# A hybrid layer on one core: gated mixers in two buffer sets, delta preparation in two parts, a new instruction order

## The chip, the core and the metric

The kernel runs on one core of one Trainium2 chip. Five engines have each a queue of their own: TensorE (PE) multiplies, VectorE (DVE) and ScalarE (ACT) compute on SBUF and PSUM, GpSimd (POOL) computes on SBUF and issues the indirect transfers, and SyncE (SP) issues the other transfers. They meet through semaphores. The metric is device time in microseconds, the median of several runs. A profile is taken of one execution, and its span goes from the first to the last instruction.

## The reference, cut

```
x: 2048 tokens x 128                          (the two MoE layers share their weights)
x = x + gated(layernorm(x));  x = x + moe(layernorm(x))
x = x + delta(layernorm(x));  x = x + moe(layernorm(x))

gated:  q = silu(x Wq); v = x Wv; log_f = log_sigmoid(x Wk + delta); k = 1 - exp(log_f)
        per token, 2 heads of 64:  S = S * exp(log_f)[:, None] + k[:, None] v[None];  o = q S
        o = rmsnorm(o * sigmoid(x G1 G2)) * norm_w;  return o Wo
delta:  q, k, v = silu(causal conv of 4 taps(x W))   4 heads of 32, one stream of 2048
        chunks of 32: att = inverse of a unit triangular matrix, u = att v, w = att (k beta)
        chunk after chunk: u' = u - w S;  o = q S + local u';  S = S + k^T u'
        fir_s, fir_l = causal filters of 3 and 31 taps on v
        hid = gelu([x, fir_s, fir_l, o] W_fuse1 + b);  weights p of four paths = f(hid W_fuse2 + b)
        return rmsnorm(p0 fir_s + p1 fir_l + p2 o + p3 v) W_o
moe:    16 experts 128 -> 256 -> 128, top 2 of softmax(x Wr + br), gelu;  return x + weighted sum
```

## The kernel before

The 2048 tokens are four blocks of 512 (four tiles of 128). Each block goes through the same stages: `gated`, then a MoE (`route` and `expert`), then delta preparation (`pre`, with the filters `taps` on VectorE and `fir` on ScalarE and GpSimd), then `scan`, then a second MoE and the store. Two things tie a block to the one before: the gated state (one chain of 16 small steps, L1511 to L1520) and the delta state (`scan`, L1650 to L1662). `route` finds the top two experts and the row of each token in a table of 23 tiles; `expert` turns six groups of tiles (L950), multiplies them up (L963) and down (L973) with a gelu between (L664), and at its end POOL gathers the rows back (L567), for which VectorE waits at the stage's last step (L1417) before it adds them. MoE m is that of gated block m for m below 4, and of delta block m - 4 from 4 on.

`pre` is long: norm, transposes, a convolution of four tiles that alternate between two banks (L1089 to L1097), the norms of q and k, four transposes, products of chunks (L1123), a substitution of 14 rounds on VectorE (L1616 to L1628), a solve on TensorE (L1136, five passes with ScalarE copies) and a last transpose with its copy (L807). `scan` has a body of 16 steps of two halves, each TensorE, VectorE, TensorE, VectorE (L1185, L1654, L1204, L1661), and a tail: copies, the fused gate network (`hidden`, L1172), its softmax, the mix, a norm, and the output product, added to X at L1724. In steps 8 to 12 of the body TensorE also transposes the filters' results (L1196) and multiplies half of the hidden layer into the bank D0.

Eight PSUM banks: F0 and F1 for the MoE, G0 and G1_ for `gated`, D0 to D2 and STATE for `scan`; `pre` uses D1 and D2 for block 0 and G0 and G1_ after that (L240). In SBUF there are two sets of delta buffers, used in turn; `gated` lives in views of the odd set (L171 to L190). So preparation 1 waits for the last gated block (L1080, L742, L1561), and each gated block waits for the last add of the one before (L989).

The order of the instructions is written out by hand, and it is the same list for every engine. Each stage is a generator that yields between its steps; `STEP_AT` gives each step an offset, `STARTS` gives each pass a start, all steps of all stages are sorted by start plus offset, and each engine issues its part of every step in that order (`in_order`). The numbers set the order alone; waiting is done by semaphores. An engine that waits holds up everything behind it in its queue.

## Time and profile before

| | |
|---|---|
| median of 3 runs | 1098.35 us (1090.54 to 1100.17) |
| profiled execution | 1085.27 us, its span 1083.5 us |
| busy: PE / DVE / ACT / POOL | 678.2 / 464.2 / 341.0 / 325.9 us |
| mean granted clock of TensorE | 0.736 |
| read from and written to HBM | 37.39 and 20.32 MB |

Shares of the span are averages over stages with different limits, so the span is read by stretches: from the last add of a gated block (L1547) or of a delta block (L1724) to the first step of a scan (L1654). Busy time is the time in which at least one instruction of that engine runs. The granted clock is a mean over a stretch, as a part of full speed; TensorE has two levels, 1.2 and 2.4 GHz, and 0.75 says that it had each for half of the time.

### The profile page before, as it was taken

What the parts mean: (1) busy time and instruction counts of PE and PEld (TensorE: products, weight loads), DVE (VectorE), ACT (ScalarE), POOL (GpSimd) and SP (SyncE); (2) the same over time, 40 slices, a digit from 0 to 9 for tenths busy, and PEclk for the clock granted to TensorE, in tenths of its full rate; (3) what the DMA queues carried; (4) which work ended last, traced back from release to release, by engine and by line L of the source; (5) the groups of instructions that cost most, each with busy time, mean ns of one, the idle gap of its engine ahead of it and who ended that gap; (6) DMA issues with size and microseconds to landing.
All of it is one profiled execution on the core that took longest, in us unless ns stands there. A gap on an engine that the chain in (4) does not pass through costs nothing. (4 is left out here: it accounts for less than half of the span.)

```text
span 1083.5 us, 17489 instructions
## 1 busy us (share of the span) xinstructions
PE 678.2 (63%) x6842; PEld 541.5 (50%) x6842; DVE 464.2 (43%) x1475; ACT 341.0 (31%) x783; POOL 325.9 (30%) x291
## 2 busy tenths in 40 slices
PE   2466594667747699455765898237888057972372
PEld 1353583457635477343664765234667045761262
DVE  2445433542855523353353323954245664232310
ACT  1313331343433222311463433331245230340041
POOL 4002103303384100431356107453033742004202
PEclk9555696777766589767886995665998565995597
DMA  8400411220010310104114100001310003211231
GB/s 224 126 1 12 134 38 37 72 74 19 21 38 15 113 38 11 47 19 115 42 38 135 47 28 21 10 2 40 88 38 31 27 12 99 65 38 29 78 95 56
DMA packets 95361, 58.83 MB, mean 54 GB/s; under 512 B 8384, under 2 KB 92720, under 8 KB 95280
## 3 DMA queue, kind: packets, MB, share of 16 engines
q1 hardware_dynamic: 87024, 47.23, 14.9%
q0 software_dynamic: 4096, 8.40, 2.7%
q10 hardware_dynamic: 4160, 2.10, 0.8%
q8 instruction: 54, 0.88, 0.3%
q14 instruction: 27, 0.22, 0.1%
HBM read 37.39 MB, written 20.32 MB: 53 GB/s over the span
## 5 line engine op out<-in xcount | busy, mean ns | idle before, releaser
L596 POOL TENSOR_TENSOR R<-R 128x512 f32<-128x512 f32 x88 | 117.0, 1330 | 131.9 <-ACT R L821 125.6
L664 ACT ACTIVATE h<-bank,b1c 128x128 f32<-128x128 f32 x256 | 73.1, 368 | 151.5 <-PE bank L963 151.4
L567 POOL DMA_INDIRECT got<-slot_outs,slot x64 | 64.3, 1004 | 142.3 <-issue 142.0
L963 PE MATMUL bank<-xsT,W 128*128 128x128 f32 x512 | 87.9, 325 | 20.8 <-DVE xsT L1412 17.7
L1412 DVE COPY xsT<-bank 128x512 f32<-128x512 f32 (+1 forms) x48 | 32.1, 668 | 156.1 <-PE bank L950 156.0
L963 PEld LDWEIGHTS bank<-xsT,W 128*128 128x128 f32 x512 | 77.2, 230 | 30.0 <-DVE xsT L1412 22.1
L553 POOL DMA_INDIRECT slot_rows<-xn_moe,slot x64 | 62.9, 983 | 89.1 <-DVE slot L1368 72.1
L895 PE MATMUL bank<-ident,R 128*128 128x128 f32 x112 | 25.6, 372 | 101.1 <-DVE R L1721 73.2
L973 PE MATMUL bank<-W,h 128*128 128x128 f32 x512 | 84.2, 304 | 0.0
L973 PEld LDWEIGHTS bank<-W,h 128*128 128x128 f32 x512 | 72.7, 211 | 4.8 <-issue 1.8
L950 PE MATMUL bank<-ident,xs 128*128 128x128 f32 x184 | 36.0, 327 | 58.2 <-ACT h L664 38.0
L895 PEld LDWEIGHTS bank<-ident,R 128*128 128x128 f32 x112 | 17.2, 188 | 106.0 <-DVE R L1721 74.0
L821 ACT ACTIVATE R<-vT,firl 128x512 f32<-128x512 f32 x84 | 59.9, 727 | 23.2 <-POOL R L596 23.2
L579 POOL TENSOR_TENSOR sdr<-sd,mhalf 128x16 f32<-128x16 f32 x8 | 24.7, 3094 | 111.7 <-DVE sd L1571 111.7
L950 PEld LDWEIGHTS bank<-ident,xs 128*128 128x128 f32 x184 | 23.7, 166 | 66.0 <-issue 54.4
L539 POOL TENSOR_TENSOR ssr<-ss,mhalf 128x8 f32<-128x8 f32 x4 | 6.6, 1660 | 162.0 <-DVE ss L1533 161.9
L672 ACT COPY os<-bank 128x512 f32<-128x512 f32 (+1 forms) x48 | 27.4, 570 | 86.0 <-PE bank L973 86.0
L1094 PE MATMUL bank<-WC,xT 128*128 128x384 f32 x128 | 51.0, 547 | 0.0
L1185 PE MATMUL bank<-Sbd,R 128*32 128x128 f32 x128 | 31.5, 336 | 26.7 <-DVE Sbd L1661 24.0
L1661 DVE TENSOR_TENSOR Sbd<-bank,same 128x128 f32<-128x128 f32 x64 | 18.6, 290 | 62.9 <-PE bank L1204 62.6
L664 ACT ACTIVATE h<-bank,b1d 128x128 f32<-128x128 f32 x112 | 32.6, 373 | 36.4 <-PE bank L963 36.3
L1654 DVE TENSOR_TENSOR R<-R,bank 32x128 f32<-32x128 f32 x64 | 18.1, 284 | 59.4 <-PE bank L1185 58.8
(293 smaller groups left out, 1432.3 us busy)
## 6 DMA issues: line engine op xcount, KB each, us to landing
WD<-in_L_ffn_W SPq DMA_DIRECT2D x112, 128.0 KB
xs<-slot_rows SPq DMA_DIRECT2D x40, 256.0 KB, 3.0
slot_outs<-os SPq DMA_DIRECT2D x40, 256.0 KB, 2.3
slot_rows<-zeros SPq DMA_DIRECT2D x2, 1472.0 KB, 14.2
W<-in_L_ffn_W ACTq DMA_DIRECT2D x4, 512.0 KB, 10.9
W<-in_L_ffn_W SPq DMA_DIRECT2D x1, 2048.0 KB, 9.5
xs<-slot_rows SPq DMA_DIRECT2D x8, 192.0 KB, 2.5
slot_outs<-os SPq DMA_DIRECT2D x8, 192.0 KB, 2.0
```

Of the source, the lines that this page charges most:

```text
L553: pool.indirect_dma_start(xs_dram[m % 2][:, :], bass.IndirectOffsetOnAxis(slot[:, m % 2, i:i + 1], 0), fn.xn[:, i // 2, :], None).then_inc ...
L567: pool.indirect_dma_start(got[:, i, :], None, os_dram[m % 2][:, :], bass.IndirectOffsetOnAxis(slot[:, m % 2, i:i + 1], 0)).then_inc(d_got, 16)
L596: pool.tensor_tensor(dst, dst, s.tap[:, j % 2, :], ALU.add).then_inc(p_tap, 1)
L664: ins = act.activation(h[:, p % 2, i % 2, j, :], tile(F0, i % 2 * HH + j), ACT.Gelu, bias=b1t[:, j:j + 1])
L821: act.activation(dst if first else s.tap[:, j % 2, :], src, ACT.Copy, scale=w[:, i:i + 1]).then_inc(s_prod, 1)
L895: mm = pe.transpose(tile(dst, t), src[:, t, :], ident[:, :])
L950: mm = pe.transpose(tile(F0, i), xs[:, g % 2, i, :], ident[:, :])
L963: mm = pe.matmul(tile(F0, i % 2 * HH + j), W1t[:, j * P:(j + 1) * P], xsT[:, i // TG % 2, i % TG, :], start=True, stop=True)
L973: mm = pe.matmul(tile(F1, t % TG), h[:, t // 2 % 2, t % 2, j, :], W2t[:, j, :], start=j == 0, stop=j == HH - 1)
L1094: pe.matmul(o[:, 0:CAT], s.xT[:, i + t * P:i + (t + 1) * P], WC[:, i, :], start=i == 0, stop=i == TAPS - 1)
L1185: pe.matmul(D1[r, 0:P], s.wT[:, n * CH:(n + 1) * CH], Sbd[:, :], start=True, stop=True, skip_group_check=True).then_inc(c_wS, 1)
L1412: dve.tensor_copy(xsT[:, g % 2, 0:n, :].rearrange("p t d -> p (t d)"), F0[:, 0:n * P]).then_inc(e_sTs, 1)
```

## The change

`gated` gets views of both sets (`GatedViews`) and two bank pairs: D1 and D2 for even blocks, G0 and G1_ for odd ones. A gated block waits for the last add of the block two before, and copies the state from the other set ahead of its chain. `pre` is divided into `front` (up to the four transposes), which uses one bank, D0, for everything, and `back` (products of chunks to the last transpose). The first two fronts and backs wait for the last adds of gated 2 and 3, whose sets and banks they take. The transposes of the filters and the first half of the hidden layer leave the scan's body; they use D2 and D1 in its tail. The addition of the two filter halves moves from step 6 to step 12 of the body. `STARTS` becomes `PASSES`: each pass has a start and a pace, by which its offsets are multiplied. In the sorted order that they give

- gated 0 to 3, MoE 0, 1 and 2, route 3, front 0, back 0 and steps 0 to 4 of front 1 stand ahead of scan 0;
- MoE 0's and MoE 1's last step on VectorE stands ahead of gated 2's steps 14 to 16 and of back 0's masks;
- MoE 3, the rest of front 1, most of `taps` 0, `taps` 1 and steps 0 to 9 of back 1 lie beside scan 0, `fir` 1 beside scans 0 and 1;
- ahead of scan 1 stand the end of back 1, steps 0 to 4 of route 4 and steps 0 to 3 of front 2; beside it the rest of front 2, MoE 4 and steps 0 to 7 of back 2;
- ahead of scan 2 stand steps 8 to 12 of back 2, route 5 and the ten steps of `taps` 2; beside it MoE 5, front 3 and `fir` 2, and in its tail steps 0 to 3 of back 3;
- ahead of scan 3 stand the rest of back 3, route 6, `taps` 3 and `fir` 3; beside it MoE 6; then route 7 and MoE 7.

The rest of the diff renames: `G0`, `G1_` and the views become `A`, `B` and `g.` names in `gated`.

```diff
--- before.py
+++ after.py
...
+        class GatedViews:
+
+            def __init__(self, b, s):
+                a1, a2, a3 = (part(b.R1, i) for i in range(3))
+                a5, a6, a7 = (part(b.R2, i) for i in range(3))
+                a8, a9 = (part(b.R3, i) for i in range(2))
+                self.xn, self.xT, self.qs = b.vB, b.vT[:, VHALO:VHALO + N], b.xTn
...
+                self.og, self.osq, self.oT = block(a6), block(a7), a8
+                self.KV = b.R4[:, :].rearrange("p (c t d) -> p c t d", c=4, d=AD)
+                self.AT = b.R5[:, :].rearrange("p (h t d) -> p h t d", h=AH, d=P)
+                self.sg, self.va = (block(part(b.R6, i)) for i in range(2))
+                self.kt = block(b.R7[:, :])
...
-        sets = [DeltaSet(i) for i in range(2)]
...
+        sets = [BlockSet(i) for i in range(2)]
+
+        gn = Norm("gla", [s.gated.xn for s in sets])
...
-        def pre_banks(k):
-
-            return (G0, G1_) if k else (D1, D2)
+        def back_banks(k):
+
+            return (D1, D2) if k == 0 else (G0, G1_)
+
+        def gated_banks(k):
+
+            return (G0, G1_) if k % 2 else (D1, D2)
...
-        FIR_AT = 8
+        FIR_AT = 14
...
-            "pre": [0, 3, 9, 14, 19, 24, 29, 33, 36, 42, 47, 51, 54.5, 58, 62, 66, 70, 74, 77, 81, 84, 88],
-            "taps": [37 + 5.1 * i for i in range(VTAPS)],
-            "fir": [34.5 + 2.1 * i for i in range(TAPS_P)],
-            "scan": [1.45 * i for i in range(2 * NC)] + [47, 50, 53, 56, 58, 62, 67, 70, 73],
+            "front": [0, 3, 9, 14, 19, 24, 29, 33, 36],
+            "back": [0, 5, 9, 12.5, 16, 20, 24, 28, 32, 35, 39, 42, 46],
+            "taps": [5.1 * i for i in range(VTAPS)],
+            "fir": [2.1 * i for i in range(TAPS_P)],
+            "scan": [1.45 * i for i in range(2 * NC)] + [48, 51, 55, 58, 61, 65, 70, 73, 76],
         }
-        PRE = [176, 344, 434, 524]
-        STARTS = {
-            "fold": [4],
-            "gated": [0, 82, 167, 252],
-            "route": [83.5, 166, 251, 336, 356, 514, 604, 694],
-            "expert": [115, 195, 280, 364, 418, 541, 631, 721],
-            "pre": PRE,
-            "taps": PRE,
-            "fir": PRE,
-            "scan": [265, 433, 523, 613],
+
+        PASSES = {
+            "fold": [(4, 1)],
+            "gated": [(8.73, 0.922), (42.94, 1.249), (93.84, 1.05), (145.27, 1.098)],
+            "route": [(85.93, 1.6), (153.49, 1.102), (185.59, 1.192), (286.66, 0.729),
+                     (388.49, 1.598), (505, 0.799), (832.5, 1.251), (1060.78, 0.451)],
+            "expert": [(116.29, 0.885), (179.7, 1.37), (256.47, 1.019), (312.94, 1.152),
+                      (426.65, 1.196), (747.76, 1.111), (1016.83, 0.93), (1379.42, 0.237)],
+            "front": [(200.38, 1.325), (285.19, 0.987), (388.09, 1.116), (749.16, 1.723)],
+            "back": [(257.35, 1.094), (350.39, 0.977), (453.93, 1.482), (813.62, 0.956)],
+            "taps": [(301.44, 0.363), (322.58, 0.309), (629.06, 0.409), (835.48, 0.574)],
+            "fir": [(254.8, 0.782), (326.77, 2.244), (736.7, 0.839), (809.62, 0.702)],
+            "scan": [(308.8, 1.048), (407.59, 1.214), (741.55, 1.115), (1010.49, 0.615)],
         }
 
         order = []
-        for name, begins in STARTS.items():
-            for k, start in enumerate(begins):
+        for name, passes in PASSES.items():
+            for k, (start, pace) in enumerate(passes):
                 for i, off in enumerate(STEP_AT[name]):
-                    order.append((start + off, name, k, i))
+                    order.append((start + pace * off, name, k, i))
...
+                for i, dst in enumerate((s.fsT, s.flT)):
+                    act.wait_ge(b_ft, at(b_ft, k, i + 1))
+                    act.copy(flat(dst), D2[:, :]).then_inc(b_fts, 1)
...
                 pe.wait_ge(gn.xn_ready, at(gn.xn_ready, k, 1))
-                turn_tiles(G0, gn.xn, a_xT)
+                if k >= 2:
+                    pe.wait_ge(a_res, at(a_res, k - 2, 1))
+                turn_tiles(A, g.xn, a_xT)
                 yield
                 if k == 0:
                     pe.wait_ge(l_a, 16 * 8)
-                else:
-                    pe.wait_ge(a_res, at(a_res, k - 1, 1))
                 pe.wait_ge(a_xTs, at(a_xTs, k, 1))
...
-            def pre(k):
+            def front(k):
                 s = sets[k % 2]
-                A, B = pre_banks(k)
                 yield
                 pe.wait_ge(dn.xn_ready, at(dn.xn_ready, k, 1))
-                if k == 1:
-                    pe.wait_ge(a_res, at(a_res, NB - 1, 1))
-                elif k:
-                    pe.wait_ge(b_UWs, at(b_UWs, k - 1, 4))
-                    pe.wait_ge(b_wTs, at(b_wTs, k - 1, 1))
-                turn_tiles(A, dn.xn, b_xT)
+                if k:
+                    pe.wait_ge(b_trs, at(b_trs, k - 1, 4))
+                turn_tiles(D0, dn.xn, b_xT)
                 yield
                 pe.wait_ge(b_xTs, at(b_xTs, k, 1))
                 if k == 0:
                     pe.wait_ge(s_copied, TAPS + 1)
-                for t in range(NT):
-                    o = (B, A)[t % 2]
-                    if t >= 2:
-                        pe.wait_ge(b_s2, at(b_s2, k, t - 1))
+                o = D0
+                for t in range(NT):
+                    if t:
+                        pe.wait_ge(b_s2, at(b_s2, k, t))
                     for i in range(TAPS):
...
                 pe.wait_ge(b_sv, at(b_sv, k, 2))
-                turn_tiles(A, s.vB, b_tr)
-                yield
-                pe.wait_ge(b_kbq, at(b_kbq, k, 1))
-                turn_tiles(B, s.kn, b_tr)
-                pe.wait_ge(b_kbq, at(b_kbq, k, 2))
-                pe.wait_ge(b_trs, at(b_trs, k, 1))
-                turn_tiles(A, s.kb, b_tr)
-                pe.wait_ge(b_kbq, at(b_kbq, k, 3))
-                pe.wait_ge(b_trs, at(b_trs, k, 2))
-                turn_tiles(B, s.qn, b_tr)
-                yield
+                turn_tiles(D0, s.vB, b_tr)
+                yield
+                for i, src in enumerate((s.kn, s.kb, s.qn)):
+                    pe.wait_ge(b_kbq, at(b_kbq, k, i + 1))
+                    pe.wait_ge(b_trs, at(b_trs, k, i + 1))
+                    turn_tiles(D0, src, b_tr)
+                yield
+
+            def back(k):
+                s = sets[k % 2]
+                A, B = back_banks(k)
                 pe.wait_ge(b_trs, at(b_trs, k, 4))
+                if k < 2:
+                    pe.wait_ge(a_res, at(a_res, NB - 2 + k, 1))
+                else:
+                    pe.wait_ge(b_UWs, at(b_UWs, k - 1, 4))
+                    pe.wait_ge(b_wTs, at(b_wTs, k - 1, 1))
                 for i in range(BH + 1):
...
-                    if n in (FIR_AT, FIR_AT + 1):
-                        i = n - FIR_AT
-                        if i == 0:
-                            pe.wait_ge(b_fl, at(b_fl, k, 1))
-                        else:
-                            pe.wait_ge(b_fts, at(b_fts, k, 1))
-                        for tt in range(NT):
-                            mm = pe.transpose(tile(D0, tt), tile((s.fs, s.flA)[i], tt), ident[:, :])
-                        mm.then_inc(b_ft, 1)
-                    if FIR_AT + 2 <= n < FIR_AT + 5:
-                        j = n - FIR_AT - 2
-                        pe.wait_ge(b_fts, at(b_fts, k, 2))
-                        hidden(j, 0, D0, (s.xTn, s.fs, s.flA)[j])
...
                 pe.wait_ge(b_ds, at(b_ds, k, 1))
                 turn_tiles(D1, s.dl, b_dT)
+                pe.wait_ge(b_fl, at(b_fl, k, 1))
                 for j in range(3):
-                    hidden(j, 1, D2, (s.xTn, s.fs, s.flA)[j])
-                yield
+                    hidden(j, 0, D2, (s.xTn, s.fs, s.flA)[j])
                 yield
                 pe.wait_ge(b_ds, at(b_ds, k, 2))
-                for half, bk in enumerate((D0, D2)):
-                    hidden(3, half, bk, s.dT).then_inc(b_hid, 1)
+                hidden(3, 0, D2, s.dT).then_inc(b_hid, 1)
+                for j in range(3):
+                    hidden(j, 1, D1, (s.xTn, s.fs, s.flA)[j])
+                hidden(3, 1, D1, s.dT).then_inc(b_hid, 1)
+                yield
+                pe.wait_ge(b_hids, at(b_hids, k, 1))
+                turn_tiles(D2, block(s.fs), b_ft)
                 yield
                 pe.wait_ge(b_hids, at(b_hids, k, 2))
                 for t in range(NT):
@@ -1229,6 +1243,8 @@
                     for m in range(HH):
                         mm = pe.matmul(o, tile(s.hid[:, m, :], t), Wf2[:, m, :], start=m == 0, stop=m == HH - 1)
                 mm.then_inc(b_lg, 1)
+                pe.wait_ge(b_fts, at(b_fts, k, 1))
+                turn_tiles(D2, block(s.flA), b_ft)
...
+                    if n == 0 and k:
+                        step(dve.tensor_copy(g.SA[:, 0, :], sets[1 - k % 2].gated.SA[:, NC, :]))
+                        settle()
...
-                step(dve.tensor_copy(SA[:, 0, :], SA[:, NC, :]))
...
                 if k >= 2:
                     dve.wait_ge(b_ds, at(b_ds, k - 2, 1))
-                elif k:
-                    dve.wait_ge(a_res, at(a_res, NB - 1, 1))
+                else:
+                    dve.wait_ge(a_res, at(a_res, NB - 2 + k, 1))
...
```

## Rows read from the trace of the kernel before

**Rows 1.** The page: busy time of TensorE, its granted clock in 40 slices.

```profile
PE 678.2 (63%) x6842; PEld 541.5 (50%) x6842; DVE 464.2 (43%) x1475; ACT 341.0 (31%) x783; POOL 325.9 (30%) x291
...
PEclk9555696777766589767886995665998565995597
```

**Rows 2.** Single lines: count, duration in ns min/median/max, first and last start.

```profile
L1547 DVE TENSOR_TENSOR X<-X,bank x4: 686/687/689, 81.4 to 453.6; 128x512 f32<-128x512 f32 x4
...
L1654 DVE TENSOR_TENSOR R<-R,bank x64: 266/283/295, 345.2 to 949.7; 32x128 f32<-32x128 f32 x64
...
L1724 DVE TENSOR_TENSOR X<-X,bank x4: 686/686/689, 464.4 to 992.5; 128x512 f32<-128x512 f32 x4
```

**Rows 3.** The timeline, five moments: start, us, engine, line, operation, tiles, idle before.

```profile
313.46 0.69 DVE L1547 TENSOR_TENSOR X<-X,bank 128x512 f32<-128x512 f32 x1 [6.14 <-PE bank L1070]
...
602.40 0.28 DVE L1654 TENSOR_TENSOR R<-R,bank 32x128 f32<-32x128 f32 x1 [4.17 <-PE bank L1185]
...
716.10 1.93 PE L1136 MATMUL bank<-R 32*32 32x64 f32 x64 [1.66 <-ACT R L790]
...
737.80 0.57 ACT L807 COPY R<-bank 128x512 f32<-128x512 f32 x1
...
1013.83 0.69 DVE L1398 TENSOR_TENSOR acc<-acc,bank 128x512 f32<-128x512 f32 x1 [2.88 <-PE bank L934]
```

**Rows 4.** Stretches: length, PE, PEld, DVE, ACT, POOL busy (instructions), clock, DMA share, GB/s.

```profile
82.00:169.00 87.00, 61.86 (x470) 50.92 (x470) 37.37 (x114) 32.85 (x78) 13.63 (x12) 0.74 0.21 63
82.00:343.00 261.00, 169.56 (x1679) 137.98 (x1679) 130.50 (x419) 95.13 (x208) 81.69 (x68) 0.72 0.16 46
116.00:166.00 50.00, 42.69 (x401) 38.36 (x400) 16.19 (x40) 19.10 (x56) 1.67 (x1) 0.86 0.27 80
169.00:190.00 21.00, 7.38 (x25) 4.71 (x25) 9.18 (x51) 1.97 (x4) 9.77 (x10) 0.55 0.09 25
343.00:465.00 122.00, 90.48 (x731) 72.55 (x731) 46.64 (x130) 35.01 (x84) 24.35 (x21) 0.76 0.17 49
465.00:602.00 137.00, 86.46 (x1046) 71.54 (x1047) 61.46 (x232) 51.96 (x125) 60.77 (x50) 0.76 0.25 73
602.00:721.00 119.00, 79.50 (x862) 59.55 (x865) 58.04 (x173) 38.69 (x83) 40.00 (x29) 0.74 0.07 20
721.00:739.00 18.00, 10.01 (x299) 8.39 (x288) 10.81 (x34) 7.69 (x16) 9.41 (x7) 0.68 0.01 2
739.00:871.00 132.00, 87.90 (x919) 67.65 (x921) 61.75 (x191) 45.60 (x102) 47.18 (x36) 0.79 0.16 46
871.00:893.00 22.00, 10.56 (x336) 8.76 (x324) 15.87 (x44) 7.49 (x15) 10.34 (x8) 0.65 0.05 14
893.00:993.00 100.00, 68.96 (x517) 54.67 (x516) 28.05 (x89) 25.03 (x67) 18.34 (x17) 0.76 0.20 60
993.00:1083.00 90.00, 36.91 (x236) 32.46 (x236) 19.37 (x78) 17.86 (x55) 16.43 (x17) 0.69 0.24 72
1020.00:1066.00 46.00, 30.50 (x207) 27.53 (x207) 4.01 (x6) 16.50 (x52) 0.00 (x0) 0.84 0.36 106
```

**Rows 5.** Groups of instructions: count | busy us, mean ns | idle before, its releaser.

```profile
L1460 DVE TENSOR_TENSOR R<-R 128x256 f32<-128x256 f32 x8 | 7.7, 958 | 0.0
...
L1094 PE MATMUL bank<-WC,xT 128*128 128x384 f32 x128 | 51.0, 547 | 0.0
...
L753 ACT ACTIVATE thB<-bank 128x388 f32<-128x388 f32 x16 | 7.8, 494 | 51.0 <-PE bank L1096 50.9
...
L1565 DVE SCALAR_TENSOR_TENSOR R<-thB,bank 128x384 f32<-128x384 f32 x16 | 8.8, 548 | 0.1
...
L664 ACT ACT_TABLE_LOAD x7 | 9.0, 1283 | 0.1
...
L567 POOL DMA_INDIRECT got<-slot_outs,slot x64 | 64.3, 1004 | 142.3 <-issue 142.0 <-ACT R L821 0.3
...
L1642 DVE SCALAR_TENSOR_TENSOR R<-vT,firl,R 128x512 f32<-128x512 f32 x36 | 32.0, 890 | 0.1
```

241 lines of the change are left out of this document (121 added, 120 removed).

## The prediction

> **What bounds the kernel now.** I read the page first: TensorE is busy 678.2 of 1083.5 us, no engine above 63%, and the granted clock is a mixture all along the span [rows 1]. So no engine is the bound; order and waiting are. Next the stages. The three lines of [rows 2] give the first and the last time at which a block leaves the gated mixer, starts its delta scan and leaves it; [rows 3] gives the times in between that I use. Gated blocks leave at 82, 169, 314 and 454 us, because all four use the banks G0, G1_ and the odd set. The four scans start at 345, 602, 739 and 893 us and the last ends at 993. The last MoE takes the rest. Third, the stretches between those times [rows 4]. TensorE is busy 0.65 of the time from 82 to 343 us (169.56 of 261), 0.74 in scan 0, 0.63 in the 137 us between scan 0 and scan 1, and 0.41 in the last 90. The densest 50 us, gated 1 beside MoE 0, reach 0.85 (42.69 of 50). The reader is to see two things: scan 1 waits 137 us after scan 0, since block 1's delta preparation can't have its banks before gated 3 ends at 454 us; and a scan, which is a chain of small steps, takes 100 us beside a MoE alone and 119 to 132 beside a preparation too.
>
> From scan 0's first step to the end is thus a chain: four scans (122, 119, 132, 100), three gaps (137, 18, 22), and 90 us for the last route and MoE: with rounding the 738 us from 345.2 to 1083.5. The change attacks the first gap; its price is that more has to run before scan 0.
>
> **What the change does before scan 0.** Gated blocks alternate between two sets and two bank pairs, so gated k+1 needs of gated k only the state SA and its place in each engine's order. In the new order all four gated blocks, MoE 0, 1 and 2, route 3, front 0, back 0 and three convolution tiles of front 1 stand ahead of the first step of scan 0. Before, what stood there was gated 0 to 2, a fifth of gated 3, MoE 0 and 1, routes 0 to 2 and preparation 0.
>
> Gated 0 is slowed by gated 1's first half, which now lies in front of its last steps on VectorE: six half-width subtracts of 0.96 us, the decay scan and smaller ones [rows 5], about 8 us. So it ends at 82 + 8 = 90.
>
> TensorE's work from there on, in busy time: the 169.6 us of the stretch 82 to 343; MoE 2, 30.5 (the MoE that runs alone, 1020 to 1066); route 3, 36.9 - 30.5 = 6.4 (the last 90 us without that MoE); the rest of gated 3, four fifths of 61.9 - 36.9 = 25, so 20; three tiles of front 1's convolution, 3 x 51.0/16 = 9.6 [rows 4, 5]. Sum 236, less some 6 of gated 1 that are done by 90: 230 us. How densely it is packed decides. The bounds are 0.85, the densest stretch of before, and 0.65, what this stretch had: 271 or 354 us. I take 0.82, near the upper end: three chains (a gated block, a MoE, a route or front) are interleaved where two were in the dense stretch, but VectorE stands in program order behind the gather of MoE 0 and of MoE 1, and the ScalarE exponentials of gated 2, one uninterrupted step, stand ahead of MoE 0's first gelu. 230/0.82 = 280, so scan 0 starts at 90 + 280 = 370, 25 us later than before (bounds 361 and 444). This is the loss.
>
> Front uses one bank, D0, where preparation had two. Per convolution tile the tanh (0.49 us) and the product (0.55) no longer lie beside the next tile: 3 x 1.3 with two hand-overs, 4 us, and as much for three transposes in one bank [rows 5]. They lie beside MoE steps; uncovered, they would cost 8 us once per block. The new waits hold little. Front 0 and back 0 share the even set with gated 2 and wait for its last add, front 1 and back 1 for gated 3's; in each queue that add already stands ahead of them. TensorE's wait of front k for the last transpose of front k-1 is long met. SP's queue holds the MoEs' transfers alone, in the order of before. On POOL the gather of a MoE (eight indirect transfers of about 1 us [rows 5]) stands ahead of filter additions, as before; a scan asks for their end only at its thirteenth step. The SA copy moves from gated k's tail to gated k+1 and costs 0.1 us of VectorE either way; the second memset of AT lies under the first loads.
>
> Interleaving gated blocks with MoEs makes ScalarE change tables more often. The MoE's line shows seven loads of 1.28 us [rows 5]; four gated blocks add at most two each, 8 x 1.28 = 10 us of an engine that is busy 31%; taken as covered. The Trainium skill (ScalarE: Activation LUTs, What ACT_TABLE_LOAD costs) puts a change of table at about 2.66 us with the drain behind the load; by that the eight would be an estimated 21 us, most of it in front of gelus. The trace shows 1.28 us and no drain of that size as a row.
>
> **The scans.** The transposes of the filters and three hidden products leave the scan's body (about 4.7 us of TensorE in five of 32 half steps) for its tail, where five products and two transposes with their copies now stand behind the delta copy: about +4.5. I count zero, between -5 and +5 a scan. Scan 0 now has MoE 3, the rest of front 1, 16 of 20 filter taps on VectorE and most of back 1 beside it: like scans 0 and 2 of before (122, 132), 126. Scan 1 has MoE 4, front 2 and half of back 2, as before (119) but the whole MoE: 121. Scan 2 has MoE 5, front 3 and filter 2 but not substitution 3: 126. Scan 3 has MoE 6 alone: 100. The last 90 us are untouched.
>
> **The gaps.** Gap 0: back 1 is nearly done inside scan 0, and its last transposes lie beside route 4. VectorE has route 4's slot chain up to the expert indices (about 13 of the 21 us that the last route takes to its last add) and two tiles of front 2 ahead of scan 1's first subtraction, 2 x 4.3 (3.2 + 0.5 + 0.55): 22 us, not 137. Gap 1: back 2's solve, the whole of route 5 (993 to 1014.5 in the last one, 21 us [rows 3, 4]) and then ten filter taps in one run, 10 x 0.89 [rows 5], stand ahead of scan 2: 33, against 18. Gap 2: half of substitution 3 (7 rounds of about 1 us) and route 6's norm, then the solve (716.1 to 738.4, 22 us [rows 3]) and some taps: 42, against 22. So the sum of the gaps is 97 where it was 177.
>
> **The sum.** 370 + 126 + 22 + 121 + 33 + 126 + 42 + 100 + 90 = 1030 us of span, against 1083.5: 25 lost before scan 0, 78 won after it. The profiled execution took 1.8 us more than its span, and the median of the runs is 1098.35/1085.27 = 1.012 of it: (1030 + 1.8) x 1.012 = 1044 us.
>
> **Rivals.** *The early stretch runs much faster (0.20).* The granted clock was 0.86 in the dense 50 us, 0.55 in the 21 us from 169 to 190 in which TensorE was busy 0.35, and 0.72 over 82 to 343 [rows 4]: between its two levels, 1.2 and 2.4 GHz, the clock followed the work. If the new stretch holds 0.86, the 230 us shrink by 0.72/0.86 to 193, at 0.82 dense 235: scan 0 starts at 325, and with scans of 118, 115, 118 and 100, gaps of 18, 28 and 35 and 88 at the end the span is 945, the time 958. The Trainium skill (TensorE: Matmul & The Clock Gate, What's actually happening) says the same in general: idle is the throttled state and activity lifts it; the rows agree. Against it: matmuls wait here for other engines more than for the array, and a faster clock doesn't shorten those waits.
>
> *Slower: the early stretch doesn't get denser (0.15).* Place: VectorE's waits for the gathers of MoE 0 and MoE 1, with gated 2's last steps and back 0's masks behind them, and TensorE behind those. Price: at the old 0.65 scan 0 starts at 444, and 444 + 660 = 1104 of span, 1119 us. It decides from a start of 423 on (1083.5 - 660), a packing of 0.69. For it: that packing is what this very stretch had with fewer chains. Against: its idle parts, like 169 to 190, were waits of one chain alone.
>
> *No change (0.13).* The preparations aren't taken off the chain after all: back 2 and back 3 stand so late in the order that their whole substitution and solve (some 60 us each) follow the scan: gaps of 60 and 62 instead of 33 and 42, span 1077, time 1092. For it: scan 2's first step does stand behind all of back 2, and back 3's substitution begins in scan 2's tail. Against: both begin before the scan ends.
>
> **How the numbers follow.** My forecast has 0.52 and its own range, from a packing of 0.85 to 0.74 and 25 us on gaps and scans together, is 1010 to 1101. The others have 0.20, 0.15 and 0.13. The whole range, 965 to 1115, leaves out the outer half of the fast and of the slow rival. A few runs tell one per cent from no change here. Faster by over 1% (below 1087): 0.50 of the forecast, all of the fast rival and the lower edge of the no-change one, 0.73; within 1%: most of the no-change rival and a little of the forecast and of the slow one, 0.13; slower: the rest, 0.14.
>
> **What would show it.** Right: gated blocks end near 90, 160, 215 and 300 us; scan 0 starts near 370; scan 1 starts within 30 us of scan 0's end; the gaps grow from first to last. Wrong: scan 0 starting before 340 or after 420; a body of a scan above 80 us beside a MoE alone; more than fifteen table loads at the MoE's line; scan 3 starting within 25 us of scan 2's end. The weakest step is the packing before scan 0: each 0.05 moves the end by some 18 us.

## The result, and the profile after

The changed kernel takes 979.75 us in the median of 4 runs (979.06 to 988.65). The kernel before took 1094.44 us beside it (1087.59 to 1100.17). The ratio is 0.896, with a 95% interval from 0.889 to 0.904. The forecast was 1044 us, in a range from 965 to 1115: the direction was right, and the gain is about twice the one forecast.

The profiled execution took 988.65 us, its span 986.8. It is the slowest of its four, and the profile of before, 1085.27 us, took less than any of the four runs of before. A second profile of the changed kernel (run `a_again` below), 975.57 us with a span of 973.8, lies at the median of the six runs of `a_again`, 975.64. I use both.

The page after: TensorE has as much to do as before (678.2 us in [rows 1]) and does it in a shorter span.

```profile
PE 684.4 (69%) x6842; PEld 551.2 (56%) x6842; DVE 456.4 (46%) x1475; ACT 339.1 (34%) x782; POOL 322.1 (33%) x291
...
PEclk9765668856587879697777589557997556996597
```

The single lines that answer to [rows 2]: the add of the gated block, the first step of a scan, the add of the delta block. Gated blocks leave between 89 and 301 us (454 before), and the scans start between 390 and 816 us (345 to 893 before).

```profile
L1569 DVE TENSOR_TENSOR X<-X,bank x4: 686/688/689, 89.2 to 300.5; 128x512 f32<-128x512 f32 x4
...
L1679 DVE TENSOR_TENSOR R<-R,bank x64: 264/283/295, 390.2 to 856.8; 32x128 f32<-32x128 f32 x64
...
L1749 DVE TENSOR_TENSOR X<-X,bank x4: 689/689/690, 505.6 to 897.4; 128x512 f32<-128x512 f32 x4
```

Stretches after, columns as in [rows 4]: from 90 us to scan 0, the bodies of the four scans (from the first VectorE step to the last), the gap before scan 3, and the last route and MoE.

```profile
90.00:390.00 300.00, 232.87 (x2155) 194.20 (x2155) 149.05 (x523) 114.56 (x269) 104.29 (x92) 0.74 0.22 63
390.20:461.30 71.10, 62.12 (x677) 47.63 (x676) 35.19 (x86) 22.35 (x59) 18.23 (x13) 0.78 0.20 57
526.30:598.30 72.00, 61.97 (x662) 45.49 (x662) 25.85 (x69) 21.33 (x53) 21.51 (x16) 0.74 0.23 66
671.60:734.10 62.50, 57.74 (x453) 43.40 (x454) 19.54 (x61) 29.48 (x73) 25.01 (x20) 0.94 0.21 60
780.90:815.50 34.60, 18.15 (x421) 15.51 (x421) 29.77 (x92) 14.44 (x26) 26.12 (x22) 0.55 0.05 15
815.50:858.80 43.30, 40.07 (x334) 29.08 (x332) 12.29 (x37) 9.27 (x30) 0.18 (x1) 0.81 0.32 92
898.00:986.80 88.80, 37.09 (x236) 32.63 (x236) 19.39 (x78) 18.15 (x56) 24.18 (x25) 0.71 0.28 81
```

The bodies of before, for comparison:

```profile
345.20:422.00 76.80, 64.69 (x561) 50.93 (x560) 28.77 (x69) 23.32 (x57) 8.78 (x9) 0.76 0.21 61
602.40:674.30 71.90, 63.73 (x681) 46.30 (x684) 22.84 (x73) 22.69 (x55) 20.71 (x15) 0.85 0.10 29
739.20:820.90 81.70, 65.80 (x708) 48.02 (x706) 29.22 (x99) 22.98 (x55) 18.77 (x14) 0.84 0.20 58
892.80:951.70 58.90, 50.02 (x391) 37.48 (x389) 18.71 (x62) 12.18 (x37) 7.78 (x8) 0.75 0.27 79
```

The forecast's terms beside both profiles (us):

| term | before | forecast | profile with the result | profile at the median |
|---|---|---|---|---|
| start of scan 0 | 345.2 | 370 | 390.2 | 383.6 |
| scans 0 to 3 | 120, 118, 132, 100 | 126, 121, 126, 100 | 116, 115, 109, 83 | 109, 116, 109, 83 |
| gaps 0 to 2 | 137, 18, 21 | 22, 33, 42 | 20, 30, 35 | 20, 30, 35 |
| after scan 3 | 90 | 90 | 88.8 | 88.7 |
| span | 1083.5 | 1030 | 986.8 | 973.8 |

The first gap went as said. Against the profile at the median the scans are 56 us shorter than the sum had them, the gaps 12, and the start is 14 later. So the question for the experiments is the scans: they were meant to stay as they were.

### The profile page after: what moved, and what is told of

It is laid out like the page before. It is cut to its first block and busy times, and to the rows that moved or that the text cites. A ratio compares the mean times of both kernels' runs of the same rounds, so it can differ in the third digit from the quotient of the medians.

```text
span 986.8 us, 17505 instructions
## 1 busy us (share of the span) xinstructions
PE 684.4 (69%) x6842; PEld 551.2 (56%) x6842; DVE 456.4 (46%) x1475; ACT 339.1 (34%) x782; POOL 322.1 (33%) x291
## 5 line engine op out<-in xcount | busy, mean ns | idle before, releaser
L581 POOL DMA_INDIRECT got<-slot_outs,slot x64 | 62.6, 977 | 133.9 <-issue 71.9
L982 PE MATMUL bank<-xsT,W 128*128 128x128 f32 x512 | 90.8, 333 | 12.6 <-DVE xsT L1430 9.2
L982 PEld LDWEIGHTS bank<-xsT,W 128*128 128x128 f32 x512 | 79.7, 238 | 22.0 <-DVE xsT L1430 14.2
L992 PE MATMUL bank<-W,h 128*128 128x128 f32 x512 | 90.9, 321 | 0.0
L992 PEld LDWEIGHTS bank<-W,h 128*128 128x128 f32 x512 | 77.3, 224 | 8.4 <-issue 5.9
L914 PE MATMUL bank<-ident,R 128*128 128x128 f32 x144 | 31.2, 356 | 60.6 <-DVE R L1746 28.0
L914 PEld LDWEIGHTS bank<-ident,R 128*128 128x128 f32 x144 | 21.2, 182 | 66.7 <-DVE R L1746 28.7
L969 PEld LDWEIGHTS bank<-ident,xs 128*128 128x128 f32 x184 | 24.7, 171 | 58.0 <-issue 43.9
L1111 PE MATMUL bank<-WC,xT 128*128 128x384 f32 x128 | 48.7, 527 | 1.9 <-DVE R L1585 1.9
L1213 PE MATMUL bank<-R 32*128 32x128 f32 x128 | 36.5, 370 | 11.5 <-DVE R L1679 11.5
L1686 DVE TENSOR_TENSOR Sbd<-bank,same 128x128 f32<-128x128 f32 x64 | 18.6, 290 | 54.8 <-PE bank L1213 54.5
L1158 PE MATMUL bank<-R 32*32 32x64 f32 x1024 | 26.5, 283 | 22.8 <-ACT R L810 18.5
L982 PE MATMUL bank<-xsT,WD 128*128 128x128 f32 x224 | 36.3, 309 | 7.0 <-ACT h L679 3.8
```

The source lines that it names most:

```text
L581: pool.indirect_dma_start(got[:, i, :], None, os_dram[m % 2][:, :], bass.IndirectOffsetOnAxis(slot[:, m % 2, i:i + 1], 0)).then_inc(d_got, 16)
L914: mm = pe.transpose(tile(dst, t), src[:, t, :], ident[:, :])
L969: mm = pe.transpose(tile(F0, i), xs[:, g % 2, i, :], ident[:, :])
L982: mm = pe.matmul(tile(F0, i % 2 * HH + j), W1t[:, j * P:(j + 1) * P], xsT[:, i // TG % 2, i % TG, :], start=True, stop=True)
L992: mm = pe.matmul(tile(F1, t % TG), h[:, t // 2 % 2, t % 2, j, :], W2t[:, j, :], start=j == 0, stop=j == HH - 1)
L1111: pe.matmul(o[:, 0:CAT], s.xT[:, i + t * P:i + (t + 1) * P], WC[:, i, :], start=i == 0, stop=i == TAPS - 1)
```

## The experiments

Three theories for the scans. *Moved*: taking the filter transposes out of the body shortened them more than the tail lost. *Company*: a scan takes the length that the order's other work beside it gives it, and the new order puts less beside scans 2 and 3. *Clock*: the same instructions run at another granted clock. All runs are read by one table: start of scan 0, bodies, tails (from the last VectorE step of the body to the block's add), gaps, and the end of scan 3, in us of the profiled execution; then the median of the runs and the ratio to the kernel before, measured beside it.

| run | start | bodies | tails | gaps | end | median | ratio, 95% |
|---|---|---|---|---|---|---|---|
| before | 345.2 | 76.8 72.0 81.7 59.0 | 43.0 46.4 50.6 41.5 | 137.4 18.4 21.3 | 993.2 | 1094.44 | |
| after | 390.2 | 71.1 72.0 62.5 43.3 | 45.0 43.1 46.8 39.3 | 20.0 30.2 34.6 | 898.0 | 979.75 | 0.889-0.904 |
| b_tail | 345.9 | 71.4 66.5 80.1 55.4 | 52.8 48.4 59.0 47.8 | 139.0 18.4 21.3 | 1006.1 | 1104.13 | 1.002-1.010 |
| a_scan3_body | 379.6 | 67.9 72.6 62.4 52.4 | 45.3 43.1 46.8 34.2 | 20.0 30.2 34.8 | 889.2 | 980.16 | 0.889-0.901 |
| a_hand | 449.8 | 79.9 82.6 85.2 57.5 | 63.0 51.9 56.6 45.9 | 41.9 15.8 19.2 | 1049.5 | 1144.19 | 1.038-1.051 |
| a_moe6_dense | 378.2 | 63.8 72.2 62.5 52.8 | 45.5 43.1 46.8 40.8 | 18.8 30.2 34.6 | 889.5 | 987.33 | 0.897-0.908 |
| a_scan3_bare | 384.9 | 62.9 70.5 62.3 34.6 | 43.3 43.1 46.8 32.2 | 20.1 30.2 34.8 | 865.8 | 1009.69 | one run |
| a_back3_beside | 381.5 | 70.9 72.1 87.6 42.5 | 44.9 43.1 57.5 39.3 | 20.0 29.3 24.3 | 913.2 | 1002.94 | 0.906-0.920 |
| a_routes_late | 380.0 | 65.5 103.7 87.6 53.8 | 43.5 57.2 60.1 50.1 | 11.9 11.6 25.3 | 950.3 | 1038.63 | 0.941-0.953 |
| a_route6_late | 390.2 | 71.0 71.5 65.8 56.8 | 44.9 43.1 46.8 46.7 | 20.0 28.1 30.5 | 915.6 | 1001.19 | 0.903-0.919 |
| a_taps2_early | 382.4 | 67.5 71.9 67.5 42.5 | 47.6 44.9 46.9 39.2 | 18.6 19.7 32.2 | 880.8 | 973.84 | 0.885-0.896 |
| a_front2_early | 389.9 | 65.6 66.0 62.4 48.8 | 54.8 43.1 46.9 38.5 | 19.0 30.2 34.8 | 900.0 | 984.90 | 0.891-0.904 |
| a_front2_taps2 | 384.8 | 71.5 68.0 67.3 55.0 | 57.1 44.9 46.9 37.5 | 19.0 19.7 32.2 | 903.9 | 984.02 | 0.887-0.903 |
| a_again | 383.6 | 65.2 72.9 62.5 43.3 | 43.5 43.1 46.8 39.3 | 20.0 30.2 34.6 | 885.1 | 975.64 | 0.887-0.897 |
| a_taps2_again | 385.8 | 63.0 67.0 67.4 55.0 | 43.2 44.9 46.9 37.4 | 20.1 19.7 32.2 | 882.7 | 974.49 | 0.882-0.893 |
| a_bare_fill | 383.1 | 63.0 73.3 62.3 40.8 | 43.5 43.1 46.8 29.7 | 20.0 30.2 34.8 | 870.5 | 1014.21 | one run |
| a_gap2_fill | 384.9 | 64.7 73.2 62.3 40.6 | 43.6 43.1 46.8 39.3 | 20.0 30.1 34.3 | 882.8 | 973.29 | 0.884-0.897 |
| a_taps2_fill | 391.9 | 71.1 71.5 70.8 40.6 | 45.0 44.9 46.9 39.3 | 20.0 21.1 34.2 | 897.0 | 971.75 | 0.883-0.891 |
| a_beside_fill | 376.5 | 63.8 72.6 62.4 48.9 | 45.5 43.1 46.8 37.4 | 18.8 30.2 34.8 | 880.9 | 975.62 | 0.889-0.897 |

The profiled executions of `a_front2_taps2` (994.01 us) and `a_taps2_fill` (987.32 us) lie 10 and 16 us above the medians, so their ends are not compared.

### The moved transposes alone, and moved back

`b_tail` is the kernel before with nothing but the move into the tail:

```diff
-        FIR_AT = 8
+        FIR_AT = 14
...
-                    if n in (FIR_AT, FIR_AT + 1):
-                        ...
-                        for tt in range(NT):
-                            mm = pe.transpose(tile(D0, tt), tile((s.fs, s.flA)[i], tt), ident[:, :])
-                        mm.then_inc(b_ft, 1)
...
+                turn_tiles(D2, block(s.fs), b_ft)
...
+                turn_tiles(D2, block(s.flA), b_ft)
```

> The kernel before, and of the change only this: the transposes of the filters and the first half of the hidden layer go from the scan's body to its tail. Theory T (the move shortens the scans): bodies of 59 to 82 us lose 8 to 12 each, tails gain at most 2, so 25 to 40 us less: about 1050 to 1065 us. Rival O (the scans are shorter because the new order puts less beside them): body and tail cancel, within 8 us of the kernel before. My prediction counted zero here.

It is 0.6% slower, 1104.13 against 1097.12 us. The bodies got shorter by 5.4, 5.5, 1.6 and 3.6 us, the tails longer by 9.8, 2.0, 8.4 and 6.3.

```profile
345.90:417.30 71.40, 58.91 (x542) 46.22 (x540) 28.73 (x69) 22.21 (x55) 9.19 (x9) 0.78 0.22 66
609.10:675.60 66.50, 57.04 (x664) 41.91 (x667) 22.38 (x73) 21.52 (x53) 18.03 (x14) 0.90 0.11 31
742.50:822.50 80.00, 63.96 (x683) 46.25 (x685) 29.20 (x99) 22.05 (x54) 18.79 (x14) 0.82 0.20 60
902.90:958.30 55.40, 46.50 (x372) 34.32 (x370) 18.65 (x62) 11.06 (x35) 7.79 (x8) 0.74 0.29 85
```

The forecast had counted zero, between -5 and +5 us a scan; the four give +4.4, -3.5, +6.8 and +2.7. *Moved* falls: by itself, in the old order, the move costs some 7 us (2 to 11 by the interval).

`a_scan3_body` is the changed kernel with the move undone in scan 3 alone:

```diff
-                for i, bk in enumerate((D2, D1)):
+                for i, bk in enumerate((D0, D2) if k == NB - 1 else (D2, D1)):
...
+                    if k == NB - 1 and n in (8, 9):
+                        ...
+                        for tt in range(NT):
+                            mm = pe.transpose(tile(D0, tt), tile((s.fs, s.flA)[n - 8], tt), ident[:, :])
+                        mm.then_inc(b_ft, 1)
```

> The changed kernel, with scan 3 alone put back: its transposes and its first hidden half are in the body again, in D0, which no front uses any more by then. Scan 3 took 82 us, a body of 43 and a tail of 39. T: body 53 to 55, tail 37, the end 8 to 10 us later. O: body 47, tail 35, the end within 2 us.

980.16 us, no difference that could be told from the changed kernel. The body of scan 3:

```profile
802.60:855.00 52.40, 49.34 (x354) 36.38 (x352) 12.39 (x37) 10.46 (x32) 0.19 (x1) 0.71 0.26 76
```

The body is as long as *Moved* had it (53 to 55), the tail of 34.2 us as short as the rival had it (35). Scan 3 as a whole is 86.6 us instead of 82.6, and part of the 4 us can be the clock (0.71 in its body, 0.81 after). In this profile the move is worth at most 4 of the 18 us by which scan 3 got shorter.

### The new structure in the old order

`a_hand` keeps both sets, both bank pairs and the divided preparation, and orders the steps close to the list of before, with all paces 1. It can't be the same list: front 0 and back 0 now share a set with gated 2, so preparation 0 and scan 0 stand 76 later in it than before, and route 4 and MoE 4 stand 62 and 15 later.

```diff
-            "gated": [(8.73, 0.922), (42.94, 1.249), (93.84, 1.05), (145.27, 1.098)],
+            "gated": [(0, 1), (82, 1), (167, 1), (252, 1)],
...
-            "front": [(200.38, 1.325), (285.19, 0.987), (388.09, 1.116), (749.16, 1.723)],
-            "back": [(257.35, 1.094), (350.39, 0.977), (453.93, 1.482), (813.62, 0.956)],
+            "front": [(252, 1), (344, 1), (434, 1), (524, 1)],
+            "back": [(294, 1), (386, 1), (476, 1), (566, 1)],
...
-            "scan": [(308.8, 1.048), (407.59, 1.214), (741.55, 1.115), (1010.49, 0.615)],
+            "scan": [(341, 1), (433, 1), (523, 1), (613, 1)],
```

> The changed kernel's buffers, banks, fronts, backs and scan tail, with an order close to the hand-written one of before: all paces 1, gated blocks one after the other (0, 82, 167, 252), MoEs as before but for MoE 4, 18 later, front 0 behind gated 2 and front 1 behind gated 3 with their backs 42 later. Theory O (order and overlap bring the gain, the second set only permits it): scan 0 at 420 to 450 us, since preparation 0 no longer lies beside gated 2 and gated 3, then scans of 118 to 132 and gaps as before, 1090 to 1150 us. Rival B (the buffers and banks bring it, in any order): 1000 to 1060 us.

1144.19 us, 4.5% slower than before. The gaps do shrink, by 100 us in sum. But scan 0 starts at 449.8 us, 105 later than before, and the scans are 52 us longer in sum.

```profile
90.00:378.00 288.00, 192.74 (x1455) 159.20 (x1454) 119.13 (x371) 95.69 (x219) 67.64 (x60) 0.70 0.20 57
...
90.00:449.80 359.80, 233.71 (x2114) 194.49 (x2112) 156.19 (x483) 121.56 (x277) 100.98 (x87) 0.70 0.18 50
...
449.80:529.70 79.90, 63.21 (x413) 42.60 (x415) 29.61 (x113) 17.82 (x45) 16.23 (x12) 0.74 0.19 56
```

From 90 to 378 us TensorE is busy 192.74 of 288, 0.67; the changed kernel has 0.77 (221.55) in the same stretch. Over all of the stretch up to its scan 0 it is 233.71 of 359.8, 0.65. This is the place and the size of the prediction's slow rival (0.65, scan 0 at 444), but not its mechanism. The rival named VectorE's waits for the gathers of MoE 0 and MoE 1. No wait for a gather shows before scan 0, neither here nor in the changed kernel; here VectorE waits three times for POOL's step in the norm of a route (engine, what it waits to write, the engine and line waited for, sum, times, longest), where the changed kernel waits 0.2 us:

```profile
DVE xn_moe L1303 <- POOL rstd_moe L529: 30.5, 3, 16.4
```

So the structure permits the gain and does not make it in any order. What the old structure would take in a better order was not run.

### What lies beside a scan

`a_moe6_dense` gives MoE 6 the old pace relative to scan 3, `a_scan3_bare` moves it behind scan 3 (and route 7 further back):

```diff
-                      (426.65, 1.196), (747.76, 1.111), (1016.83, 0.93), (1379.42, 0.237)],
+                      (426.65, 1.196), (747.76, 1.111), (1019.1, 0.615), (1379.42, 0.237)],
```

```diff
-                     (388.49, 1.598), (505, 0.799), (832.5, 1.251), (1060.78, 0.451)],
+                     (388.49, 1.598), (505, 0.799), (832.5, 1.251), (1140, 0.451)],
...
-                      (426.65, 1.196), (747.76, 1.111), (1016.83, 0.93), (1379.42, 0.237)],
+                      (426.65, 1.196), (747.76, 1.111), (1062, 0.93), (1379.42, 0.237)],
```

> The changed kernel, with MoE 6 issued beside scan 3 at the density that it had in the kernel before (1.3 MoE steps for each half step of the scan, from the ninth half step on, where the changed kernel has 0.87 and goes on into the tail). O: the body of scan 3 grows from 43 to 52 to 56 us, the tail shrinks by 2 to 3, the end 6 to 10 us later. T: body 43 to 46, the end within 3 us.

> The changed kernel, with MoE 6 and route 7 behind scan 3, so that nothing lies beside it. This prices the company. Both theories: 2.2 us a step, so a body of 35, a tail of 36, scan 3 some 71 us; MoE 6 then stands alone, 41 us, and the end is 30 to 35 us later. If the body stays at 43, company isn't what sets its length.

The bodies of scan 3, the dense one first:

```profile
795.90:848.70 52.80, 45.61 (x375) 33.95 (x374) 13.81 (x39) 12.53 (x40) 0.16 (x1) 0.84 0.28 81
```

```profile
799.00:833.60 34.60, 29.98 (x222) 17.93 (x220) 9.77 (x33) 0.00 (x0) 0.13 (x1) 0.50 0.25 71
```

With 375 TensorE instructions beside and in the body it is 52.8 us, with 334 (the changed kernel) 43.3, at nearly the same clock (0.84 and 0.81); alone, with 222, it is 34.6, at 0.50, the lower level all along. The prediction had said "MoE 6 alone: 100", as before. The company had the same name, but at pace 0.93 a smaller part of that MoE lies beside the body: 334 instructions, against 372 in `b_tail`, whose body has lost the transposes too (391 with them, in the kernel before). At the old density scan 3 with its tail is 93.6 us instead of 82.6, so the density is 11 of scan 3's 18 us. In the time of the whole kernel the two can't be told apart (ratios 0.897 to 0.908 and 0.889 to 0.904). The bare order loses overall (1009.69 us, in its one run): the MoE that is no longer hidden comes behind.

`a_back3_beside` puts front 3 and back 3 beside scan 2, as the order of before did with a whole preparation:

```diff
-            "front": [(200.38, 1.325), (285.19, 0.987), (388.09, 1.116), (749.16, 1.723)],
-            "back": [(257.35, 1.094), (350.39, 0.977), (453.93, 1.482), (813.62, 0.956)],
+            "front": [(200.38, 1.325), (285.19, 0.987), (388.09, 1.116), (742.7, 1.115)],
+            "back": [(257.35, 1.094), (350.39, 0.977), (453.93, 1.482), (789.5, 1.115)],
```

(`taps` 3 and `fir` 3 move with them, to 784 and 781.)

> The changed kernel, with front 3, back 3 and both filters of block 3 set beside scan 2 at the spacing that they had in the kernel before, so that substitution 3 runs inside the scan again. Scan 2 took 109 us and the gap behind it 35. Theory C (company sets a scan's length): scan 2 grows by 12 to 20, the gap shrinks by 10 to 15, the end within 8 us of the changed kernel. Rival F (a hidden preparation is free): scan 2 grows by under 5, the gap shrinks by 12, the end 8 to 12 us earlier.

```profile
661.90:749.60 87.70, 69.56 (x723) 52.34 (x723) 26.33 (x77) 36.74 (x84) 36.79 (x26) 0.83 0.16 46
```

Scan 2 grows by 36 us (body 62.5 to 87.6, tail 46.8 to 57.5), the gap shrinks by 10, and the time is 1002.94 us. I had counted 126 us for scan 2 without the substitution beside it, 6 less than before. The substitution with the rest of a preparation is worth 36 there, and only 10 in the gap. The company theory had the direction, and a third to a half of the size (12 to 20 us). The 36 are also more than the 23 us by which scan 2 got shorter (132 to 109), at another clock (0.83 against 0.94), so they show what a preparation costs there, and not the exact price of what was taken away.

*Company* holds for scans 2 and 3: more beside them makes them longer. The number of instructions is not the measure, though. Scan 0 has 677 TensorE instructions in its body after the change, and takes 71.1 us at a clock of 0.78; in `b_tail` it has 542, and takes 71.4 at 0.78. What lies beside it is other work, back 1 with its many short products where most of gated 3 lay before.

### Using it further

If work costs less in a gap than beside a scan, or the other way round, other positions should pay. Five orders try this. `a_routes_late` starts routes 4 to 6 and their MoEs behind the next scan's first step, with front 2 ten later and the taps of block 2 early; `a_route6_late` does this for route 6 alone; `a_taps2_early` lays the ten filter taps that stood alone in gap 1 beside scan 1; `a_front2_early` starts front 2 beside the tail of scan 0; `a_front2_taps2` does both of the last.

```diff
-                     (388.49, 1.598), (505, 0.799), (832.5, 1.251), (1060.78, 0.451)],
+                     (409, 1.2), (743, 1.0), (1012, 0.6), (1060.78, 0.451)],
...
-                      (426.65, 1.196), (747.76, 1.111), (1016.83, 0.93), (1379.42, 0.237)],
-            "front": [(200.38, 1.325), (285.19, 0.987), (388.09, 1.116), (749.16, 1.723)],
+                      (435, 1.15), (764, 1.0), (1028, 0.72), (1379.42, 0.237)],
+            "front": [(200.38, 1.325), (285.19, 0.987), (398, 1.116), (749.16, 1.723)],
...
-            "taps": [(301.44, 0.363), (322.58, 0.309), (629.06, 0.409), (835.48, 0.574)],
+            "taps": [(301.44, 0.363), (322.58, 0.309), (470, 0.6), (835.48, 0.574)],
```

(`a_route6_late`: route 6 at (1012, 0.6) and its MoE at (1028, 0.72) alone. `a_taps2_early`: `taps` 2 at (470, 0.6) alone. `a_front2_early`: front 2 at (372, 1.0) alone.)

> The changed kernel, with routes 4, 5 and 6 issued behind the first step of the next scan in place of ahead of it, their MoEs 8 to 17 later in the list, front 2 ten later, and the taps of block 2 as in a_taps2_early. The gaps (20, 30, 35 us) should shrink to what the end of the back needs: 8, 15 and 30. C: the routes then lie in the scans and lengthen each by 4 to 8, so the end is 5 to 20 us earlier, 960 to 975 us. F: 945 to 955 us.

> The changed kernel, with route 6 alone moved from the gap into scan 3 (its first step behind the scan's first) and MoE 6 behind it. The run with all three routes in the scans was 58 us slower, but moved front 2 and two more MoEs as well; this prices one route by itself. C: gap 2 (35 us) shrinks by 8 to 10, scan 3 (82) grows by 18 to 24, the end 9 to 15 us later. F (the loss there came from front 2 and MoE 4, not from routes): scan 3 grows by under 8, the end no later.

> The changed kernel, with the ten VectorE filter taps of block 2 beside scan 1 in place of the run of ten between the end of back 2 and scan 2 (661.7 to 671.6 us, with the last transpose's copy done at 662.2). Gap 1 shrinks by 9 us. C: scan 1 grows by 3 to 7 (ten taps of 0.73 us in front of its subtractions), the end 2 to 6 us earlier. F: scan 1 grows by under 1, the end 8 to 9 us earlier.

> The changed kernel, with front 2 issued in the tail of scan 0 and the gap behind it, so that scan 1 has none of it (in the changed kernel five of its nine steps lie in scan 1's body, which takes 72 us). C (company sets a scan's length, and costs it more than the same work costs in a tail or gap): scan 1's body falls to 52 to 60, tail 0 and gap 0 grow by 8 to 14 together, the end 2 to 8 us earlier. Rival P (what scan 1's body waits for is MoE 4 and filter 1 only): its body stays above 66, the end 5 to 12 us later.

> The changed kernel with both moves, front 2 into scan 0's tail and gap 0, the taps of block 2 beside scan 1. C: the two gains add, 962 to 973 us. P: no better than the taps alone, 974 us or more.

`a_routes_late` is a plain miss: both theories had it faster than the changed kernel, and it took 1038.63 us. The gaps shrank by 36 us in sum, but scan 1 grew by 46, scan 2 by 38 and scan 3 by 21. Two of the longest waits in the body of scan 1:

```profile
ACT thB L769 <- PE bank L1113: 24.3, 4, 10.8
DVE beta L1584 <- ACT thB L769: 20.6, 4, 5.8
```

All four tiles of front 2's convolution now lie beside the scan, so VectorE stands four times for a tile's tanh, 20.6 us in all, with the small steps of the scan behind it in the same queue; the changed kernel has one such wait there, of 5.1 us. But the two banks of the kernel before did not avoid it: the body of its scan 1, 72.0 us long, has four of these waits too.

```profile
DVE beta L1564 <- ACT thB L753: 14.9, 4, 4.3
```

So these waits are not the price of the single bank, and 15 us of them stood in a body of 72 us before. What makes this body 103.7 us long was not tested singly: VectorE has 121 instructions in this body where the changed kernel has 69, the slot chain of route 4 among them.

`a_route6_late` (1001.19) loses too. Its scan 3 body, 56.8 us, ran at a clock of 0.58, so company and clock can't be told apart in it; its tail is 7.4 us longer at nearly the same clock (0.89 for 0.87), with 207 TensorE instructions in it for 172, so there it is the company.

`a_taps2_early` did what the rows said: `taps` 2 had stood alone ahead of scan 2, as forecast. The timeline of the changed kernel:

```profile
660.60 0.69 DVE L1416 TENSOR_TENSOR acc<-acc,bank 128x512 f32<-128x512 f32 x1 [2.88 <-PE bank L953]
...
661.72 9.93 DVE L1667 SCALAR_TENSOR_TENSOR R<-vT,firl,R 128x512 f32<-128x512 f32 x9
```

Gap 1 fell from 30.2 to 19.7 us. Scan 1, which has the taps beside it now, grew by some 1 us where the company theory had 3 to 7; scan 2 rose by 5, with 455 TensorE instructions in its body for 453 and a clock of 0.88 for 0.94. At 973.84 us it can't be told from the changed kernel; run again beside it on the same chip (`a_taps2_again`, 974.49 against 975.64) it can't either. `a_front2_early` took 6 us off the body of scan 1, to 66.0, where the company theory had 52 to 60, and scan 0's tail grew by 10; 984.90 us. The two together: 984.02, where that theory had 962 to 973. For scan 1, then, its forecasts failed: what the body won by having less beside it, the tail of scan 0 lost.

### The clock

What was left over were differences between bodies of the same instructions. `a_again` and `a_beside_fill` are the changed kernel itself, `a_taps2_again` is `a_taps2_early` once more. In `a_gap2_fill`, and in `a_taps2_fill` on the order of `a_taps2_early`, TensorE makes four spare products behind each of the six parts of the solve before scan 3 (24 products, 48 instructions in the trace); in `a_bare_fill`, four in each of the 16 steps of the bare scan 3 (64 products, 128 instructions).

```diff
                     mm.then_inc(sig, 1)
+                    if k == NB - 1:
+                        for _ in range(fills):
+                            pe.matmul(D0[:, 0:P], ident[:, :], ident[:, :], start=True, stop=True)
```

```diff
+            def fill(n):
+                for _ in range(n):
+                    pe.matmul(D0[:, 0:P], ident[:, :], ident[:, :], start=True, stop=True)
...
+                    if k == NB - 1:
+                        fill(2)
```

> The changed kernel itself, once more, beside the next run on the same chip. It is the base for that comparison, and one more profile of the same instructions: theory H (the granted clock sets a scan body's length) expects its scan 3 body on the line that the runs so far draw: 42 to 43 us at a granted clock of 0.84, 49 at 0.69, 55 at 0.60, within 1.5 us. Median 976 to 988.

> The taps of block 2 beside scan 1, once more, against the changed kernel on the same chip. Gap 1 was 10.5 us shorter and scan 2 five longer: 3 to 8 us under the changed kernel's median if that is right, no difference if the 6 us of the first time were the clock's.

> The run with nothing beside scan 3 (body 34.6 us at a granted clock of 0.50, TensorE busy 0.87 of it), plus two spare 128x128 products into an unused bank in every half step of scan 3, 64 in all. H: the clock of the body rises to 0.7 or more and the body is no longer for all the added work, 30 to 37 us. Without H (the body is a chain of latencies plus TensorE's work): the clock stays near 0.5 and the body grows by 64 x 0.2 to 0.4, to 47 to 60 us.

> The changed kernel, plus four spare 128x128 products behind each pass of solve 3, in the gap before scan 3, where TensorE was busy half of the time at a clock of 0.55. H: scan 3's body begins at the higher clock, its mean clock is 0.9 or more and it takes 39 to 42 us; the gap grows by under 3; the end 0 to 4 us earlier. Without H: body as before, the gap 2 to 5 us longer.

> The order with taps 2 early, and four spare TensorE products behind each pass of solve 3, in the gap before scan 3. In two of the three profiles of that order without the spare products, scan 3's body took 55.0 us at a granted clock of 0.60, in the third 42.4 at 0.84. If the clock sets the body's length, and the work in the gap before it sets the clock, the body is 39 to 43 us here at 0.84 or more, and the median falls by 4 to 10 us against the 974 of the same order without the products, to 964 to 970. If the clock only goes along with the length (a slow scan leaves TensorE idle, and the clock follows), the body can be 55 us again and the median stays at 974 or rises by the products' own time.

> The changed kernel itself, beside the run with the spare products on one chip. Both theories: 972 to 982 us, scan 0's body between 63 and 72 us and scan 3's 42 to 44 at a clock near 0.81; scans 1 and 2 as in the other profiles of it, 72 to 73 and 62.5.

The same kernel three times: scan 0's body took 71.1 us at 0.78 in the profile above, and in `a_again`

```profile
383.60:448.90 65.30, 55.99 (x692) 43.36 (x690) 35.56 (x86) 23.13 (x63) 18.26 (x13) 0.90 0.22 63
```

65.3 us at 0.90; in `a_beside_fill` 63.8 at 0.92, and there scan 3's body took 48.9 at 0.69 instead of 43.3 at 0.81:

```profile
794.60:843.50 48.90, 45.84 (x334) 33.11 (x332) 12.30 (x37) 9.27 (x30) 0.21 (x1) 0.69 0.28 81
```

In `a_taps2_again` scan 3's body with its 334 TensorE instructions, 42.5 us at 0.84 in `a_taps2_early`, took 55.0 at 0.60; the first line is the gap before it:

```profile
758.00:790.20 32.20, 15.63 (x421) 13.46 (x421) 29.83 (x93) 14.17 (x26) 24.33 (x20) 0.62 0.04 12
...
790.20:845.20 55.00, 52.09 (x334) 37.71 (x332) 12.25 (x37) 9.46 (x30) 2.33 (x3) 0.60 0.25 75
```

With the spare products, `a_gap2_fill` and then `a_taps2_fill`, gap and body:

```profile
768.70:803.00 34.30, 21.24 (x469) 18.64 (x469) 28.46 (x92) 14.32 (x26) 25.44 (x21) 0.70 0.04 13
...
803.00:843.60 40.60, 36.42 (x334) 26.69 (x332) 12.29 (x37) 9.52 (x30) 1.02 (x2) 0.92 0.34 99
```

```profile
783.00:817.20 34.20, 21.07 (x469) 18.50 (x469) 28.53 (x93) 14.30 (x27) 25.47 (x21) 0.70 0.04 13
...
817.20:857.80 40.60, 36.47 (x334) 26.65 (x332) 12.29 (x37) 9.54 (x30) 1.06 (x2) 0.92 0.34 99
```

In the order of the changed kernel the gap is no longer with them (34.3 us for 34.6), in that of `a_taps2_early` it is 2 us longer (34.2 for 32.2). In both the clock in the body is 0.92, and the body is 40.6 us. Eight profiles have these 334 instructions without the spare products, at clocks from 0.60 to 0.85, and take 42.5 to 55.0 us. Work added to TensorE ahead of the scan made the scan shorter; so here the clock makes the length and does not only follow it. One product of the scan shows it singly (count, then busy us and mean ns): L1213 in the body of scan 3 in `a_taps2_again`, in `a_again`, and in `a_gap2_fill`, where it is L1216.

```profile
L1213 PE MATMUL bank<-R 32*128 32x128 f32 x32 | 10.9, 433 | 0.4 <-DVE R L1679 0.4
```

```profile
L1213 PE MATMUL bank<-R 32*128 32x128 f32 x32 | 9.3, 376 | 0.2 <-DVE R L1679 0.2
```

```profile
L1216 PE MATMUL bank<-R 32*128 32x128 f32 x32 | 8.3, 343 | 0.6 <-DVE R L1682 0.5
```

433 ns at 0.60, 376 at 0.81, 343 at 0.92. (The profile models where a product ends; the body's length, taken from VectorE's steps, does not hang on that.) The Trainium skill (TensorE: Matmul & The Clock Gate, What's actually happening) says that the throttled state is the default and that activity lifts it; these runs agree, with the numbers above.

`a_bare_fill` met its expectation in the clock and failed it in the length: with the spare products the bare scan's body ran at 0.88, but took 40.8 us instead of 34.6.

```profile
800.00:840.80 40.80, 40.80 (x347) 30.50 (x345) 9.81 (x33) 0.00 (x0) 0.18 (x1) 0.88 0.21 61
```

TensorE was busy all of it, 24.7 us with the spare products themselves. In the scan spare work took TensorE's time; in a gap whose TensorE waits for others it cost 0 to 2 us. What the bare scan would take at a full clock stays open.

In time the spare products give little: `a_gap2_fill` 973.29 against 975.64 us of the changed kernel on the same chip, within the spread. `a_taps2_fill` has 971.75 against 975.62, ratios to before of 0.8868 and 0.8928 whose intervals overlap; its expectation had 964 to 970. It has the lowest median of all, 0.4% under the changed kernel beside it, and is not shown to be faster.

## Why the prediction was right and wrong

**Gap 0, the main mechanism: right.** The gated blocks leave at 90, 175, 221 and 301 us (forecast 90, 160, 215, 300), back 1 is off the chain, and the gap is 20 us instead of 137 (forecast 22).

**Start of scan 0: work right, packing a little off.** The sum of TensorE's work was 230 us; the stretch from 90 to 390 has 232.87. The packing is 232.87/300 = 0.776, not 0.82, so the scan starts at 390 (384 at the median) instead of 370. The gathers that the prediction named as VectorE's hindrance show no wait in this stretch; what keeps the packing at 0.78 was not tested. The clock was 0.74 here; over the runs with this code, 90 to 378 us had clocks between 0.72 and 0.78, and the start lay between 392 and 376.

**The scans: the step that failed.** Each scan got the length of a scan of before with company of the same name, 473 us in sum, and 417 were measured (profile at the median). Scan 3 got 100, the time of before, because it has the same MoE beside it; that less of the MoE lies beside it was in the new paces and wasn't counted (11 of 17 us shown). Scan 2 got only 6 us for the substitution taken away, and came out 17 below that; the run that puts a preparation beside it again makes it 36 us longer, which shows the cause and not its exact share. Scans 0 and 1 come out 17 and 5 us below the forecast: 6 us of scan 0 go with the clock (0.90 against 0.78), and the rest stays open: scan 0 has more TensorE instructions in it than before, and is shorter. So the name of the company does not give a scan's length; for scans 2 and 3 its amount is shown to move it.

**One bank for a front: right.** It was taken as covered. VectorE's waits for a tile's tanh are 53.0 us in 14 times, where they were 56.1 in 14 with two banks; the first line is before, the second after:

```profile
DVE beta L1564 <- ACT thB L753: 56.1, 14, 6.6
...
DVE beta L1584 <- ACT thB L769: 53.0, 14, 7.0
```

**The move to the tail: about right,** a small loss (some 7 us alone) where zero within 5 a scan was counted; one scan of the four lies outside the 5.

**The later gaps: right, a little long,** 30 and 35 us for 33 and 42, with `taps` 2 in one run ahead of scan 2 as described. **The last 90 us: right,** 88.8.

**Table loads: wrong, without effect.** Up to eight more were counted; the MoE's line shows six where it had seven [rows 5]:

```profile
L679 ACT ACT_TABLE_LOAD x6 | 7.7, 1283 | 0.1
```

The estimate of 21 us by the Trainium skill's 2.66 us a change (ScalarE: Activation LUTs, What ACT_TABLE_LOAD costs) therefore had nothing to act on, and this trace does not bear out its price. ScalarE's last step before a change ends at 72.55 us, the load runs from 72.57 to 73.85, and the next step starts at 73.86: the change takes 1.3 us in all.

```profile
71.95 0.60 ACT L709 ACTIVATE R<-bank 128x512 f32<-128x512 f32 x1 [2.95 <-PE bank L1025]
72.57 1.28 ACT L711 ACT_TABLE_LOAD   x1
73.86 0.63 ACT L714 ACTIVATE R<-R 128x512 f32<-128x512 f32 x1
```

**From span to time: the wrong way.** The factor 1.012, from one profile to the median of three runs, added 12 us; for the changed kernel the profile at the median needs none (975.57 and 975.64), and the one with the result would need 0.991. Of the miss of 64 us this is 12, and the span 52. That 979.75 us lies inside the whole range is luck: the forecast's own range ended at 1010, and the whole one went down to 965 for the fast rival, which fell.

**The rivals.** *Much faster before scan 0*: fell. The clock stayed at 0.74 and the start came later, not earlier; that its 958 us is nearer to the result than 1044 has another cause, the scans. *Slower, unpacked start*: fell for the kernel as changed; `a_hand` has its packing and its start with this structure in a hand-written order, by other waits than the ones named. *Preparations stay on the chain*: fell, gaps 30 and 35 instead of 60. Of the signs of error named, none came: no body above 80 us, the start between 340 and 420, scan 3 not within 25 us of scan 2's end, no more than fifteen table loads. None of them asked whether a scan gets shorter, so none could have shown the step that failed.

## What to carry to other kernels

When stages are reordered, look at how much lies beside each stage, and not only at its name; the length of a scan's body was 43 us with 334 TensorE instructions in it and 53 with 375, with the same MoE beside it by name. A count compares only the same kind of work: scan 0 took 71 us with 542 instructions and with 677 of another mixture, at the same clock. The second set of buffers was worth nothing in the one hand-written order that was run (1144 us, against 980 in the new one): structure and order have to be costed together. Before two profiles are compared stage by stage, compare the granted clock of the stage.

## What the runs showed of the hardware

I had not expected that a stage of the same instructions varies by so much with the granted clock from one execution to the next: 63.8 to 71.1 us for scan 0's body (0.92 to 0.78) and 43.3 to 48.9 for scan 3's (0.81 to 0.69) in the changed kernel. Nor that 24 spare products in a gap in which TensorE waits anyway raise the clock of the stage behind it from 0.81 to 0.92 without making the gap longer (34.3 us for 34.6; 2 us longer in the other order). What decides the clock that a scan starts with in one execution and not in the next stays open.
